# The first head pair projected in its natural order and spread by DMA, with all eight of its maxima ahead of the first scores

### What does this kernel compute?

```python
x = x + attention(layernorm(x))       # 16 heads of 64, D = 128, post-norm inside, x is [4, 1024, 128]
x = x + moe(layernorm(x))             # 8 experts of 512, top 2, relu
# attention: q, k, v = x Wq + bq, x Wk + bk, x Wv + bv
#   scores = q k / 8 ; attn = softmax(scores) ; ctx = attn v
#   y = x + ctx Wo + bo ; out = layernorm(y) * gamma + beta
```

### Which lines change?

- Pair 0 is projected like the others: k0, q, k1 once for both heads, into q_nat and k_nat. Its weights are no longer written twice. Its high and low halves go to the stacks by DMA; the order of SyncE's issues is q high, k high, q low, k low of pair 0, then k high, q high, q low, k low of pair 1.
- The first six maxima of pair 0 read q_nat and k_nat, high part by high part on 64 rows; the last two read the stacks. All eight stand ahead of the scores of step 0. A filler of three matmuls ahead of the first row is gone.
- q_nat and k_nat have two buffers each, by the parity of the pair; writers wait for the placing of the pair before the last.
- Pair 0's second half of v is projected in step 1, and pair 2's k1 and q in steps 3 and 4 instead of 1 and 2.
- The DMAs of the first weights and of the bias columns are issued by SyncE behind x, no longer by ScalarE beside it. The transposes of x wait for one tile each.
- The large casts of the weights' high half (128x768) move from ScalarE to GpSimd, that of v into step 3; the low half of the first weights moves from GpSimd to VectorE.

```diff
-FIRST = [(0, "k0h0"), (0, "qh0"), (0, "k1h0"), (1, "k0"), (1, "k1"), (1, "q"),
-         (0, "v0"), (0, "k0h1"), (0, "qh1"), (0, "k1h1"), (0, "v1")]
-FIRST_BANK = [2, 3, 6, 7, 2, 3, 7, 6, 2, 3, 6]
-BY_BANK6 = (2, "k1")
-
-BY_POOL = [what for what in FIRST if what[0] == 1 or what[1][0] == "v"]
+FIRST = [(0, "k0"), (0, "q"), (0, "k1"), (1, "k0"), (1, "k1"), (1, "q"), (0, "v0")]
+FIRST_BANK = [2, 3, 6, 7, 2, 3, 6]
+BY_BANK6 = (0, "v1")
+
+BY_POOL = FIRST[2:]
 
 
 def through_bank7(g):
 
     p, s = divmod(g, STEPS)
     if p == 0:
-        return [("proj", 2, "k0"), ("proj", 2, "k1"), ("proj", 2, "q"), ("rows", 0, 1), ("proj", 1, "v0"),
-                ("proj", 1, "v1"), ("rows", 1, 0), None][s]
+        return [("proj", 2, "k0"), ("proj", 0, "v1"), ("rows", 0, 1), ("proj", 2, "k1"), ("proj", 2, "q"),
+                ("proj", 1, "v0"), ("rows", 1, 0), ("proj", 1, "v1")][s]
...
-FIRST_MAX = 6
-MAX_DONE = [7, 8, 9, 10, 12, 14, 15, 16]
+FIRST_MAX, NATURAL_MAX = 8, 6
+MAX_DONE = [8, 8, 9, 10, 12, 14, 15, 16]
...
-    return g < 2
+    return g == 1
...
-        q_nat, k_nat = sb("q_nat", [P, 2, QUERIES], F16), sb("k_nat", [P, 2, KEYS], F16)
+        q_nat, k_nat = sb("q_nat", [P, 2, 2, QUERIES], F16), sb("k_nat", [P, 2, 2, KEYS], F16)
...
+            sp.dma_start(stage[:, 0:2, 0:P], dram["w_first"][:, 0:2, 0:P]).then_inc(s_w0, 16)
+            sp.dma_start(cols[:], dram["cols"]).then_inc(s_cols, 16)
...
-            def place_k(pair):
+            def place_k_high(pair):
 
                 b = pair % STACKS
                 sp.wait_ge(s_phi, PROJ_AT[pair, "k1"] + 1)
                 for h in range(2):
                     r = slice(h * HEAD, (h + 1) * HEAD)
-                    sp.dma_start(k_stack[0:HEAD, b, h, :], k_nat[r, 0, :]).then_inc(s_kq[b], 16)
-                    sp.dma_start(k_stack[HEAD:P, b, h, :], k_nat[r, 0, :]).then_inc(s_kq[b], 16)
+                    sp.dma_start(k_stack[0:HEAD, b, h, :], k_nat[r, pair % 2, 0, :]).then_inc(s_kq[b], 16)
+                    sp.dma_start(k_stack[HEAD:P, b, h, :], k_nat[r, pair % 2, 0, :]).then_inc(s_kq[b], 16)
+
+            def place_k_low(pair):
+                b = pair % STACKS
+                if pair == 0:
+                    sp.wait_ge(*low_done((0, "k0")))
                 sp.wait_ge(*low_done((pair, "k1")))
                 for h in range(2):
-                    sp.dma_start(k_one[0:HEAD, b, h, :], k_nat[h * HEAD:(h + 1) * HEAD, 1, :]).then_inc(s_lo1[b], 16)
-
-            def place_q(pair):
+                    sp.dma_start(k_one[0:HEAD, b, h, :],
+                                 k_nat[h * HEAD:(h + 1) * HEAD, pair % 2, 1, :]).then_inc(s_lo1[b], 16)
+
+            def place_q_high(pair):
                 b = pair % STACKS
                 sp.wait_ge(s_phi, PROJ_AT[pair, "q"] + 1)
                 for h in range(2):
-                    high = q_nat[h * HEAD:(h + 1) * HEAD, 0, :].unsqueeze(1).to_broadcast([HEAD, 2, QUERIES])
+                    high = q_nat[h * HEAD:(h + 1) * HEAD, pair % 2, 0, :].unsqueeze(1).to_broadcast([HEAD, 2, QUERIES])
                     sp.dma_start(q_both[0:HEAD, b, h, :, :], high).then_inc(s_kq[b], 16)
+
+            def place_q_low(pair):
+                b = pair % STACKS
                 sp.wait_ge(*low_done((pair, "q")))
                 for h in range(2):
-                    sp.dma_start(q_stack[HEAD:P, b, h, :], q_nat[h * HEAD:(h + 1) * HEAD, 1, :]).then_inc(s_kq[b], 16)
-
-            def first_q_max(h):
-
-                sp.wait_ge(s_phi, PROJ_AT[0, f"qh{h}"] + 1)
-                sp.dma_start(q_max[0:HEAD, 0, h, :], q_stack[0:HEAD, 0, h, :]).then_inc(s_qm[h], 16)
-
-            first_q_max(0)
-            place_k(1)
-            place_q(1)
-            first_q_max(1)
+                    sp.dma_start(q_stack[HEAD:P, b, h, :],
+                                 q_nat[h * HEAD:(h + 1) * HEAD, pair % 2, 1, :]).then_inc(s_kq[b], 16)
+
+            place_q_high(0)
+            place_k_high(0)
+            place_q_low(0)
+            place_k_low(0)
+            place_k_high(1)
+            place_q_high(1)
+            place_q_low(1)
+            place_k_low(1)
...
-                pe.wait_ge(s_xn[i], 1)
                 for t in range(QT):
+                    pe.wait_ge(s_xn, QT * i + t + 1)
                     ins = pe.transpose(psum[:, i, t * P:(t + 1) * P], xn[:, QT * i + t, :], ident[:])
                 ins.then_inc(s_xT, 1)
                 keep_warm(WARM_BETWEEN[i])
...
                 pair, h, t = m // 8, m // 4 % 2, m % 4
-                if pair > 0:
+                b = pair % STACKS
+                if m < NATURAL_MAX:
+                    pe.wait_ge(s_phi, PROJ_AT[0, "k1"] + 1)
+                    r = slice(h * HEAD, (h + 1) * HEAD)
+                    q, k = q_nat[r, 0, 0, :], k_nat[r, 0, 0, :]
+                else:
                     pe.wait_ge(*stacks_placed(pair))
-                else:
-                    pe.wait_ge(*low_done((0, f"qh{h}")))
-                    pe.wait_ge(s_phi, PROJ_AT[0, f"k1h{h}"] + 1)
+                    q, k = q_stack[:, b, h, :], k_stack[:, b, h, :]
                 if UNIT_BEFORE["max", m]:
                     pe.wait_ge(*unit_free(("max", m)))
-                b = pair % STACKS
                 for i in range(2):
-                    ins = pe.matmul(unit_banks(("max", m))[:, i, :], q_stack[:, b, h, t * P:(t + 1) * P],
-                                    k_stack[:, b, h, i * 512:(i + 1) * 512], start=True, stop=True)
+                    ins = pe.matmul(unit_banks(("max", m))[:, i, :], q[:, t * P:(t + 1) * P],
+                                    k[:, i * 512:(i + 1) * 512], start=True, stop=True)
...
-                if pair == 0 and g == FIRST_USE[pair, h]:
-                    pe.wait_ge(s_qm[h], 16)
-                if pair > 0 and g == FIRST_USE[pair]:
+                if g == FIRST_USE[pair]:
                     pe.wait_ge(*second_stacks_placed(pair))
...
-            for i in range(5):
+            for i in range(3):
                 first_projection(i)
             max_tile(0)
             max_tile(1)
+            first_projection(3)
+            first_projection(4)
+            max_tile(2)
             first_projection(5)
+            max_tile(3)
             first_projection(6)
-            max_tile(2)
-            first_projection(7)
-            max_tile(3)
-            first_projection(8)
-            first_projection(9)
+            max_tile(4)
             rows_of_max(0, 0)
-            pe.wait_ge(s_red, 3)
-            keep_warm(WARM_FIRST_ROW)
-            first_projection(10)
-            max_tile(4)
             max_tile(5)
 
-            pe.wait_ge(*projection_read((0, "qh1")))
-            pe.wait_ge(*projection_read((0, "k1h1")))
+            pe.wait_ge(*projection_read((1, "q")))
...
+                if g == 0:
+                    for m in range(NATURAL_MAX, FIRST_MAX):
+                        max_tile(m)
...
-            act.dma_start(stage[:, 0:2, 0:P], dram["w_first"][:, 0:2, 0:P]).then_inc(s_w0, 16)
-            act.dma_start(cols[:], dram["cols"]).then_inc(s_cols, 16)
...
+                if what == (0, "k1"):
+                    nc.scalar.activation(k_nat[:, 0, 0, 512:1024], src, ACT.Identity, bias=bias).then_inc(s_phi, 1)
+                    nc.scalar.activation(chunk32(0), src, ACT.Identity, bias=bias).then_inc(s_c32, 1)
+                    return
...
-            weights_twice_high(0)
-            weights_twice_high(1)
-            for n in range(3):
-                weights_high(0, n)
+            nc.scalar.activation(w_hi[:, 0:2, 0:P], stage[:, 0:2, 0:P], ACT.Copy).then_inc(s_w0h, 1)
             x_high(0)
+            first_weights_high(0)
             x_high(1)
-            weights_high(1, 0)
+            first_weights_high(1)
             act.wait_ge(s_cols, 16)
-            for i in range(10):
+            for i in range(6):
                 projection_high(FIRST[i])
             rows_of_max(0, 0)
-            weights_high(1, 1)
-            weights_high(1, 2)
-            projection_high(FIRST[10])
+            projection_high(FIRST[6])
...
+            def weights_high(n):
+                pool.wait_ge(s_w1[n], 16)
+                nc.gpsimd.tensor_copy(w_hi[:, n, WF:HK], stage[:, n, WF:HK]).then_inc(s_whp, 1)
+
+            def first_weights_low(part):
+                n, c = FIRST_PART[part]
+                pool.wait_ge(s_wh, part + 1)
+                nc.gpsimd.tensor_tensor(w_lo[:, n, c], stage[:, n, c], w_hi[:, n, c], ALU.subtract).then_inc(s_wl, 1)
...
-            weights_twice_low(0)
             first_root(1)
-            weights_twice_low(1)
-            for n in range(3):
-                weights_low(0, n, 1 + n)
-            weights_low(1, 0, 4)
+            pool.wait_ge(s_w0l, 1)
+            for part in range(2):
+                first_weights_low(part)
+            weights_high(0)
+            weights_low(0)
             for what in BY_POOL[:4]:
                 projection_low(what)
-            weights_low(1, 1, 5)
```

(118 more changed lines are left out.)

12 lines of the change are left out of this document (4 added, 8 removed).

### What did one profiled run look like?

How to read it: one execution, slowest core, us unless ns; L and a number is a source line. 1 busy time by engine, 2 the same in 40 slices (tenths; PEclk the granted TensorE clock), 3 DMA queues, 4 the chain that set the end, 5 groups by cost and what they waited for, 6 DMA issues and landing times.

```text
span 242.1 us, 8490 instructions; the slowest of 8 cores (239.4 to 242.1 us)
## 1 busy us (share of the span) xinstructions
PE 230.2 (95%) x3065; PEld 170.2 (70%) x3065; DVE 176.7 (73%) x316; ACT 151.7 (63%) x231; POOL 170.6 (70%) x137
## 2 busy tenths in 40 slices
PE   6599979999999999999999999999999899999995
PEld 6454537565665665675676566788999688899994
DVE  1849687868987878978888889974647759756333
ACT  3269757467567675775857656477644566667671
POOL 5727598979949678496874968896435665866662
PEclk9979999999999999999999999999999999999999
DMA  5924555707204704630610340000000000000000
GB/s 134 260 80 97 124 130 141 278 3 184 100 3 100 187 4 116 158 98 6 157 42 3 85 115 3 0 3 3 3 4 3 4 1 3 3 0 27 3 3 22
DMA packets 10263, 16.26 MB, mean 67 GB/s; under 512 B 1896, under 2 KB 5744, under 8 KB 10224
## 3 DMA queue, kind: packets, MB, share of 16 engines
q1 hardware_dynamic: 9680, 15.55, 24.3%
q10 hardware_dynamic: 544, 0.18, 0.3%
HBM read 7.06 MB, written 0.26 MB: 30 GB/s over the span
## 4 chain that ended last, share of the span: by engine, by line
PE 82%; DVE 4%; issue 4%; ACT 3%; DMA 3%; SPq 2%; POOL 0%; ACTq 0%; DVEq 0%; POOLq 0%
PE psum L538 11%; PE psum L534 10%; PE psum L498 10%; PE psum L575 6%; PE psum L577 6%; PE psum L573 6%; PE psum L742 3%; PE psum L744 3%; PE psum L718 3%; PE psum L743 3%; PE psum L722 3%; PE psum L719 3%; DMA xb<-x 2%; PE psum L511 2%; PE psum L462 2%
## 5 line engine op out<-in xcount | busy, mean ns | idle before, releaser
L1018 POOL TENSOR_TENSOR probs_lo<-probs 128x1024 f16<-128x1024 f32 x49 | 98.2, 2012 | 36.8 <-ACT probs L882 35.8
L1110 DVE TENSOR_REDUCE mcol<-psum 128x1 f32<-128x1024 f32 x64 | 77.2, 1220 | 12.9 <-PE psum L498 12.3
L882 ACT ACTIVATE probs<-psum 128x1024 f32<-128x1024 f32 x64 | 65.5, 1024 | 29.9 <-PE psum L534 27.4
L573 PE MATMUL psum<-v_ext,probs 128*128 128x65 f16 x512 | 53.7, 192 | 0.0
L575 PE MATMUL psum<-v_ext,probs 128*128 128x64 f16 x512 | 53.7, 195 | 0.0
L577 PE MATMUL psum<-v_ext,probs_lo 128*128 128x65 f16 x512 | 53.5, 191 | 0.0
L573 PEld LDWEIGHTS psum<-v_ext,probs 128*128 128x128 bf16 x512 | 47.8, 97 | 5.8 <-issue 0.3
L575 PEld LDWEIGHTS psum<-v_ext,probs 128*128 128x128 bf16 x512 | 47.6, 97 | 5.4
L577 PEld LDWEIGHTS psum<-v_ext,probs_lo 128*128 128x128 f16 x512 | 47.6, 99 | 0.0
L916 ACT ACTIVATE h<-psum,cols_sb 128x256 f32<-128x256 f32 x64 | 29.9, 474 | 14.1 <-PE psum L722 13.5
L1033 POOL TENSOR_TENSOR h_lo<-h 128x256 f16<-128x256 f32 x48 | 30.1, 635 | 12.2 <-ACT h L916 11.2
(11 more groups left out here) (117 smaller groups left out, 432.8 us busy)
## 6 DMA issues: line engine op xcount, KB each, us to landing
stage<-late SPq DMA_DIRECT2D x9, 512.0 KB, 5.0
k_stack<-k_nat SPq DMA_DIRECT2D x28, 128.0 KB, 2.4
k_one<-k_nat SPq DMA_DIRECT2D x14, 128.0 KB, 2.4
q_both<-q_nat SPq DMA_DIRECT2D x14, 128.0 KB, 2.5
stage<-w_rest SPq DMA_DIRECT2D x3, 384.0 KB, 8.3
q_both<-q_nat SPq DMA_DIRECT2D x14, 64.0 KB, 2.3
xb<-x SPq DMA_DIRECT2D x2, 256.0 KB, 4.6
stage<-w_first SPq DMA_DIRECT2D x2, 128.0 KB, 5.3
```

The source lines that it names most:

```text
L573: pe.matmul(o, ph, v[:, 0:HEAD + 1], start=(kt == 0 and t == 0), stop=False, skip_group_check=True)
L882: nc.scalar.activation(probs[:, g % RING, :], unit_banks(("scores", g)).rearrange("p a b -> p (a b)"), ACT.Exp, scale=SCALE).then_inc(s_ex ...
L1018: nc.gpsimd.tensor_tensor(probs_lo[:, g % RING, :], p, high_half(p), ALU.subtract).then_inc(s_lop, 1)
L1110: nc.vector.reduce_max(mcol[:, pair % 2, h, t:t + 1], unit_banks(("max", m)), AX.XY).then_inc(s_red, 1)
```

### What were the times without the change?

| | before |
|---|---|
| median of 3 runs | 243.9 us |
| profiled execution | 243.68 us |
| its span on the slowest core | 242.1 us |
| TensorE busy | 230.2 us (95%) |
| VectorE busy | 176.7 us (73%) |
| ScalarE busy | 151.7 us (63%) |
| GpSimd busy | 170.6 us (70%) |
| share of TensorE in the chain that ended last | 82% |
| granted TensorE clock from 8 to 16 us | 0.79 |

### What was predicted before the run?

TensorE waits for other units in the ramp and is full later, so only an earlier or lighter full stage pays: 2.7 us gained, 0.66 us still owed, sum 2.0 us; predicted 241.8 us, between 239.9 and 244.2 us.

### What happened to the run time?

Change in run time: -1.3%.

The changed kernel takes 241.13 us (median of six runs, 240.05 to 242.0) against 244.13 us beside it: the ratio is 0.9866, with a 95% interval from 0.9828 to 0.9903. That is 3.0 us, about 1.3% faster.

A forecast was written before the change was run, and what follows sets the result against it.

The forecast's parts named there:

- the transposes tile by tile: Ramp, last four transposes of x: only the last is left instead of 1.09 us together, about 0.8 us sooner.
- x loaded alone: Start of the kernel: loading x with no other load beside it may add some tenths of a us.
- the ninth maximum waits for eighteen copies: Ramp, tile 8: its eighteen copies from SyncE land at 30.7 us; it ran at 32.92, so about 2.1 us gained.
- step 3 gains 2.7 us: Step at 34.62 us: the wait ahead of it goes too, making 2.7 us with the 2.1 us at tile 8.
- The start of the queue: SyncE's copies for the pairs: issued from 16 us on at about 0.7 us each, eighteen out near 28.6 us.
- one projection is still owed: Behind the ramp: one projection more than before is still to be done, costing 0.66 us.
- TensorE, full afterwards, keeps the 2.0 us: After the ramp: TensorE is full and should keep the summed gain of 2.0 us.
- the strongest way to the other side: First eight steps: GpSimd, given three large weight casts, falls behind; TensorE idles into a lower clock; about 245 us.
- the sum of 2.0 us: Whole kernel: 2.7 us gained by the step at 34.62 us, against 0.66 us for the projection still to do.

### Why was the prediction right, and where it was not?

The forecast was 241.8 us in a range from 239.9 to 244.2; the kernel took 241.13 us, against 244.13 us before. The change came out 1.3% faster, for which the prediction had a chance of 0.40; it held a gain or loss within 1% more likely (0.54).

**The main cause.** The stage in which TensorE is full starts sooner. The first scores of step 3 start at 28.7 us instead of 33.1 (means of the eight cores), and at step 8, where both kernels have done all but the same work, the lead is 4.0 us. About half of it is made ahead of the first projection, which starts at 10.8 us instead of 12.9: the kernel before with these early changes alone had 1.9 us of lead at step 8 and was 2.4 us faster (ratio 0.990), of which cores at full clock show 1.3 us, out of 3.0 us for the whole change. The other half is made in the ramp. On its own that half does not show in the time: with the early changes taken out again and all else kept, the kernel was 1.1% slower than before (ratio 1.0107), with the granted clock below full on 30 of 32 cores.

**Forecast: the transposes tile by tile save about 0.8 us, x loaded alone some tenths.** This step was mis-sized: the front, everything ahead of the first projection, gave 2.1 us. x landed 0.4 us sooner (4.83 to 4.46 us in the mean), which is what was meant. The transposes gave 0.5 us, not 0.8: from the normalised x to the first projection it is 0.79 us in the mean instead of 1.26. On cores at full clock it was 1.05 us before, so they gave 0.3 us there. The 0.8 was reckoned from four transposes in 1.09 us, on a core that was granted half its clock just then; at full clock they took 0.63. The miss is the normalisation. In the diff, the low halves of the first weights leave GpSimd's queue ahead of and beside it, and the prediction has no term for this. But four normalising instructions took 2.01 us beside GpSimd's casts and 1.12 us without them, and a small VectorE instruction ahead of the second reciprocal roots took 0.44 us on six of eight cores and 0.17 without them, so that the normalised x is ready 1.6 us earlier (11.65 to 10.04 us). With the casts alone put back they took 2.26 us or more on six of eight cores, x was ready at 11.53 us, and the kernel took 1.5 us more than the changed one. The Trainium skill, "SBUF — State Buffer", section "Who interferes with whom", has the rule behind this: VectorE and GpSimd share one pair of ports to SBUF, whoever has it keeps it for a whole instruction and the other stands still. By that rule, normalising instructions that need the pair wait for GpSimd's casts, and the trace agrees (2.01 against 1.12 us).

**Forecast: the ninth maximum waits for eighteen copies and runs at 30.7 us; step 3 gains 2.7 us.** The mechanism was right, the size was not. The ninth maximum is the first of pair 1, and reads stacks that SyncE fills behind those of pair 0. That queue did set it: TensorE waits 1.2 us there on the slowest core, and with 1.96 us of matmuls put back ahead, step 0 came 1.5 us later but step 3 only 0.2 us. The start of the queue was put 2.5 us too late (16 us; it was 13.55). Part is the reason above; part is that the slowest core of before, on which it was reckoned, made its first projection at half clock, in 0.43 us a matmul where the changed kernel takes 0.22. An issue took 0.7 us, as reckoned: the last of the eighteen began 12.1 us after the first, and landed 2.0 us later. The maximum ran at 27.9 us and step 3 gained 4.4 us in the mean.

**Forecast: one projection is still owed, and TensorE, full afterwards, keeps the 2.0 us.** It was owed: from step 3 to step 8 the lead falls from 4.4 to 4.0 us, less than the 0.66 us reckoned. But TensorE, full afterwards, did not keep all the rest: the lead is 3.6 us at step 9, 3.7 us at the last step, and 3.1 us in the mean span of the cores. At step 8 a 1 KB copy of a row of maxima, issued among loads of 512 KB, takes 6.0 us to land and TensorE waits 0.8 us for it on the slowest core. Near 187 us all eight cores of the changed kernel wait 0.3 us for ScalarE, where the kernel before does not. The other 0.3 us is a matter of when clock was lost. Over all timed runs it costs both kernels 0.3 us in the mean (240.77 us against 240.45 at full clock before; 237.77 against 237.47 changed), so it is no part of the 3.0 us. But in the executions profiled two cores of the kernel before lost it at 12 to 16 us, which makes the lead at step 8 look longer, and two of the changed kernel near 188 us, behind a pause of TensorE, 1.4 us each. Which core loses it is not explained by anything I ran.

**Two errors that cancelled.** The front was under-sized by about a microsecond and the losses behind step 8 were left out, so the sum of 2.0 us stood near the 3.0 us measured. That it came this near is in part luck.

**Forecast: the strongest way to the other side is GpSimd falling behind, with a lower clock, at about 245 us.** The end was real and the way was another. No wait of TensorE in the changed kernel's ramp or behind it was for GpSimd. But where the copies for the ninth maximum came late (2.9 us of waiting, with the early changes taken out), TensorE did nothing from 28 to 30 us, was granted 0.50 of its clock (1.2 GHz of 2.4) from 30 to 36 us, and the kernel took 245.9 us. The Trainium skill, "TensorE: Matmul & The Clock Gate", section "What's actually happening", says that the throttled state is the default and activity releases it. By that rule a ramp with a hole in it pays twice, and the trace agrees on most cores: the core that waited 0.9 us kept 1.00 and ended 6.2 us sooner than the one that waited 2.9 us (237.6 and 243.8 us; 2.0 us of it is the longer wait itself, and part is the 0.81 granted behind 44 us on all four cores of that one's die). Of the four cores that waited 2.3 to 2.9 us three fell to 0.50; the fourth waited 2.6 us and kept 1.00.

### What carries over to other kernels?

A ramp that is cut shorter must also be free of holes: time the longest single pause of TensorE in it, not only the sum, since with pauses of 2 to 3 us, and the clock lost behind them, a gain of 1.6 us at step 3 ended as a loss of 1.1%. When the low-priority work of one engine is moved, look at what ran beside it as well as at what waited for it; VectorE's normalisation was 1.8 times as fast once GpSimd was silent (2.01 to 1.12 us), though TensorE did not wait for GpSimd's casts. Take a term of a sum from a core that ran at full clock. And with eight cores the slowest sets the time, so compare spans core by core, those at full clock apart from the rest.

### What was not expected of the hardware?

- Four VectorE instructions of 128x128 fp32 took 1.12 us alone, 2.01 or 2.02 us beside GpSimd's casts on all eight cores, and 1.5 to 2.4 us beside those of the kernel with the casts alone put back.
- The clock falls on some cores and not on others after what looks like the same pause: near 188 us, two of eight cores of the changed kernel fell to 0.50 for about 2 us, and none in the kernel before. The six profiled executions of the changed kernel and of its variants have 15 such cores of 48; those of the kernel before and of the kernel with the early changes alone have none of 16.
- On the second chip the granted clock also fell while TensorE was full, on a whole die at once. With the matmuls of three projections put back, it was 0.81 from 44 to 48 us on cores 0 to 3, with TensorE busy for the whole stretch on core 0, and 1.00 on cores 4 to 7. None of my runs tells why.
- SyncE spends about 0.6 us to issue a copy of 64 or 128 KB within SBUF, one behind another, and now and then 1.2 to 2.0 us for a single one; eighteen in a row are 12 us, during which no engine that needs the last can go on.
